# Packed attention heads on 64 rows of the array in place of 48 and 49

## The diff under test

The row of maxima moves from row 48 to row 63 of each half. The maxima pass takes 63 rows and the scores pass 64. Rows 48 to 62 are zero in `qp`, which a new fill of the whole tile sets once at the start, and one in `kp`, as they were. Two waits for the fills count to two.

```diff
+MAX_ROW = SPAN - 1
...
                     if bt.is_number(0):
-                        sp.wait_ge(sem("k_ones"), 1)
+                        sp.wait_ge(sem("k_ones"), 2)
...
                                 hd = GH * mg + i
-                                r = SPAN * (hd % 2) + PACK
+                                r = SPAN * (hd % 2) + MAX_ROW
                                 sp.dma_start(raw(qp[r:r + 1, hd // 2, :]).rearrange("p (a b) -> p a b", b=128),
                                              raw(nm3T[NC * i:NC * (i + 1), :])).then_inc(sem("nm3_row_in"), 16)
...
                     v.memset(t[:], 1.0).then_inc(sem("v_ones"), 1)
+                v.memset(raw(qp[:]), 0.0).then_inc(sem("k_ones"), 1)
                 v.memset(raw(kp[:]), 1.0).then_inc(sem("k_ones"), 1)
...
                     n, i, c, hh = tile
-                    m, rows = (GH * mg + i) // 2, slice(SPAN * (i % 2), SPAN * (i % 2) + PACK)
+                    m, rows = (GH * mg + i) // 2, slice(SPAN * (i % 2), SPAN * (i % 2) + MAX_ROW)
...
-                    pe.wait_ge(sem("k_ones"), 1)
+                    pe.wait_ge(sem("k_ones"), 2)
...
-                            rows = slice(SPAN * (i % 2), SPAN * (i % 2) + PACK + 1)
+                            rows = slice(SPAN * (i % 2), SPAN * (i % 2) + MAX_ROW + 1)
```

## The program it belongs to

```python
xn = group_norm(x, g1, beta1)                       # x: (8, 128, 32, 32)
q, k, v = split(einsum('oc,bchw->bohw', w_qkv, xn)) # 8 heads of 16 channels, N = 1024 points
attn = einsum('bhdi,bhdj->bhij', q, k) * clip(temperature, 1e-4, 10)
attn = softmax(attn, axis=-1)                       # 1024 x 1024 for each head and image
out  = einsum('bhdj,bhij->bhdi', v, attn)
x = x + einsum('oc,bchw->bohw', w_out, out) + b_out
y = group_norm(x, g2, beta2)
return x + mlp(y)                                   # 128 -> 32 -> 128, gelu
```

## Baseline

| | before |
|---|---|
| median of 3 runs | 1956.65 us (1952.14 to 1960.46) |
| profiled execution: time, span | 1940.89 us, 1939.1 us |
| granted TensorE clock, mean | 0.832 |
| TensorE busy | 1667.5 us (86%) |
| VectorE busy | 1053.8 us (54%) |
| ScalarE busy | 817.7 us (42%) |
| chain that ended last | PE 50%, issue 26%, DVE 8%, SyncE's queue 7%, ACT 4%, DMA 3% |

### One profiled run, no edit

One profiled execution on the slowest core, in us unless ns is written; L12 is line 12 of the kernel. 1 busy time (PEld: TensorE's weight loads), 2 busy tenths in 40 slices (PEclk: granted clock), 3 DMA queues, 4 the chain that ended last, 5 costly groups with the idle time before them and its releaser, 6 DMA issues.

```text
span 1939.1 us, 20839 instructions
## 1 busy us (share of the span) xinstructions
PE 1667.5 (86%) x6481; PEld 729.4 (38%) x6481; DVE 1053.8 (54%) x1902; ACT 817.7 (42%) x1514; POOL 218.7 (11%) x201
## 2 busy tenths in 40 slices
PE   6679779989899998999899998999899979976893
PEld 2335435433443344334343344334443334322220
DVE  3434575747367644757376644856376726475301
ACT  1013202556146632655146632655246614652650
POOL 5003002100220013000210013000210021000000
PEclk6778858999889887989789888988789878896855
DMA  2000112020210311030200321030200220202001
GB/s 48 22 22 6 25 24 50 6 50 17 59 20 1 77 38 35 7 77 2 60 20 2 77 44 31 6 77 12 49 18 16 51 48 19 62 12 48 23 1 34
DMA packets 34003, 62.94 MB, mean 32 GB/s; under 512 B 16022, under 2 KB 18270, under 8 KB 33888
## 3 DMA queue, kind: packets, MB, share of 16 engines
q1 hardware_dynamic: 32800, 60.97, 14.9%
q0 software_dynamic: 1088, 0.53, 0.3%
HBM read 18.56 MB, written 4.53 MB: 12 GB/s over the span
## 4 chain that ended last, share of the span: by engine, by line
PE 50%; issue 26%; DVE 8%; SPq 7%; ACT 4%; DMA 3%; POOL 2%; DVEq 0%; POOLq 0%; ACTq 0%
PE ps L1252 49%; DVE mx L1198 3%; DMA kp<-k3l 3%; SPq L631 3%; SPq L605 2%; ACT p L933 2%; SPq L652 1%; POOL x L737 1%; DVE x L1147 1%; DVE mv L1050 0%; POOL mv L730 0%; SPq L613 0%; DMA invw<-inverse_sums 0%; DVE mx L1194 0%; DVE x L1152 0%
## 5 line engine op out<-in xcount | busy, mean ns | idle before, releaser
L1198 DVE TENSOR_REDUCE mx<-ps 128x1 f32<-128x512 f32 x1024 | 645.0, 682 | 292.8 <-PE ps L1252 292.5
L933 ACT ACTIVATE p<-ps 128x512 f32<-128x512 f32 x1024 | 552.9, 601 | 358.3 <-PE ps L1252 356.1
L1252 PE MATMUL ps<-kp,qp 48*128 48x512 f32 x1024 | 439.6, 537 | 111.8 <-DMA kp<-k3l 83.7
L1252 PE MATMUL ps<-qp,kp 49*128 49x512 f32 x1024 | 410.0, 505 | 22.6 <-ACT p L933 17.9
L1252 PEld LDWEIGHTS ps<-qp,kp 49*128 49x128 f32 x1024 | 178.8, 207 | 369.9 <-ACT p L933 226.0
L1252 PE MATMUL ps<-p,vt 128*32 128x512 f32 x2048 | 309.7, 680 | 4.8 <-ACT p L933 4.2
L1252 PEld LDWEIGHTS ps<-kp,qp 48*128 48x128 f32 x1024 | 188.9, 214 | 232.7 <-issue 125.0
L898 ACT ACTIVATE p<-ps 128x512 f32<-128x512 f32 x128 | 76.4, 597 | 231.8 <-PE ps L1252 226.6
L1252 PE MATMUL ps<-p,vT 128*128 128x512 f32 x256 | 158.3, 715 | 0.0
L769 POOL TENSOR_TENSOR acc<-acc,p 128x512 f32<-128x512 f32 x96 | 123.6, 1287 | 179.2 <-ACT p L898 178.9
L1194 DVE TENSOR_REDUCE mx<-ps 128x1 f32<-128x512 f32 x128 | 85.8, 687 | 50.1 <-PE ps L1252 49.8
(11 more groups left out here) (187 smaller groups left out, 1458.8 us busy)
## 6 DMA issues: line engine op xcount, KB each, us to landing
qp<-q3h SPq DMA_DIRECT2D x128, 64.0 KB, 2.6
kp<-k3h SPq DMA_DIRECT2D x128, 64.0 KB, 2.5
xin<-in_x SPq DMA_DIRECT2D x8, 512.0 KB, 5.4
x<-inverse_sums SPq DMA_DIRECT2D x8, 512.0 KB, 3.6
acc<-inverse_sums SPq DMA_DIRECT2D x16, 256.0 KB, 3.6
qp<-q3l SPq DMA_DIRECT2D x64, 64.0 KB, 2.5
kp<-k3l SPq DMA_DIRECT2D x64, 64.0 KB, 2.6
x3a<-x SPq DMA_DIRECT2D x8, 512.0 KB, 4.1
```

The source lines that it names most:

```text
L933: a.activation(p3[:, s % 2, i, :], ps[:, SB + (u + 1) % 3, :], ACT.Exp).then_inc(sem("p3_ready"), 1)
L1198: v.tensor_reduce(mx3[:, i, c, h:h + 1], ps[:, bank, :], AX.X, ALU.max).then_inc(sem("mx3_ready"), 1)
L1252: return nc.tensor.matmul(o, l, r, start=start, stop=stop)
```

## Forecast, written ahead of the run

The prediction took the kernel to be bound by TensorE, busy 86% of the span, where the change acts. Less low clock gave 28 us and the fill nothing: 1957 - 28 = 1929 us, range 1875 to 1963.

## Timing with the edit

New time over old: 0.9882, so faster.

| | before | after |
|---|---|---|
| median of 9 runs each | 1960.46 us (1943.41 to 1988.38) | 1942.26 us (1914.78 to 1952.02) |
| ratio | | 0.9882, 95% interval 0.9839 to 0.9925 |
| profiled execution: time, clock | 1940.89 us, 0.832 | 1952.02 us, 0.831 |

The change makes the kernel about 1% faster. The ratio leaves out slower executions, four of the nine after among them, so it lies a little under that of the two medians, 1942.26 / 1960.46 = 0.991. The two profiled executions can't show the gain: the one of before is quicker than all nine timed ones, the one of after is the slowest of its nine. So the clock is compared over all executions, each of which lists its own mean. After the change it was 0.839 in the mean of nine; before it, 0.822 in the mean of the 17 executions that ran beside the first four experiments.

What follows compares the result with a forecast made beforehand.

Steps and rivals of the forecast that it cites:

- No matmul becomes shorter at a given clock: Heads' maxima and scores on TensorE: 2048 matmuls, means 537 and 505 ns, neither shorter nor longer at a given clock.
- Rows count for the clock, also rows of zeros: Heads' stretch after a tail: active rows suggested to count, a pair filling 127 of 128 rows instead of 97, clock returning sooner.
- Less time at the low level, 7 us per image, 56 us in all: TensorE in the heads' stretches: about 7 us less low clock per image, of some 650 us at the low level.
- Each us less at the low level gives back half a us: TensorE at half speed: each us less low clock returns half, so 3.5 us per image and 28 us over eight.
- The added fill costs nothing: VectorE at the start: one more 128x4096 fill, 3.47 us, ahead of 13.76 us idle, so nothing on the path.
- The strongest way to the other side: TensorE's clock heeds only streaming columns, whatever the rows: time stays at 1957 us; chance 0.38 for within half a per cent.

Runs made afterwards that it cites:

- the first four experiments: On the kernel before: the fill alone (ratio 0.9987), 33 and 34 rows (1.0685), 16 and 17 rows (1.1302); then the whole change again (0.9907).
- the zeros in the third product: The kernel before, 48 and 49 rows, with each packed head's third 16 rows (product of high and low part) sent from zeros: 1959.8 us, ratio 1.0005.

## Review

### Why the prediction was right

**The main cause.** The kernel is faster because TensorE's clock comes back sooner from its low level (0.50 of full speed) when the heads' matmuls take 63 and 64 rows of each half of the array: the mean granted clock over all executions went from 0.822 to 0.839 (0.837 when the change ran again), and the time from 1960 to 1942 us, a ratio of 0.9882 (0.9839 to 0.9925), 0.9907 when repeated. The new fill by itself left the clock at 0.822 and the time at a ratio of 0.9987, so the gain belongs to the rest of the change: the added rows, with the row of maxima moved behind them. Going the other way agrees: with the same matmuls on 33 and 34 rows the clock fell to 0.743 and the kernel took 2088 us; on 16 and 17 rows, 0.683 and 2220 us. These two kernels leave part of the sums out and take the exponential of a sixteenth of them. What the other data in the products with the values may add to the step from 48 to 33 rows was not separated; the step from 33 to 16 is between kernels of the same scale.

**No matmul becomes shorter at a given clock: right.** A load of weights took 182 ns at the fastest and a matmul 386 ns, with 33 rows as with 63, and the matmuls of the maxima that ran wholly at full clock took 460 and 457 ns in the mean. The Trainium skill says in "TensorE: Matmul & The Clock Gate", section "Step-by-step: what each phase is for", that the time to load weights follows the number of columns and that the rows do not matter for it; those 182 ns, the same with 33 rows as with 63, agree.

**Rows count for the clock, also rows of zeros: right.** This was the step on which the forecast hung, read from a stretch behind a tail (the MLP that ends an image) where TensorE was busy for the whole of two slices of 4 us and still granted 0.50, against one with matmuls of 128 rows where the grant rose sooner. The reading came out right, but with luck, for it was thin: the clock stayed low for 17 us in the stretch shown and 10 us in the other, yet behind four of the six tails of the same trace it was back after 10 to 14 us too. The runs show the step, not these two stretches. Two runs separate the rows that a matmul takes from what they hold. With 48 rows of which 16 were zero, the kernel took 1959.8 us, ratio 1.0005 (0.9962 to 1.0047), while leaving out about as many rows cost 6.9%. With the change's added rows filled with ones in place of zeros the ratio was 0.991 (0.9873 to 0.9947), the same gain. The Trainium skill, "TensorE: Matmul & The Clock Gate", section "What's actually happening", explains the clock by how busy TensorE has been of late. These traces show that being busy is not all of it: behind the tails the kernel with 33 rows kept TensorE busy for at least 23.19 of 24 us and had 0.50 to 0.57, the one with 63 rows for as little as 22.02 us and had 0.72 or 0.79.

**Less time at the low level, 7 us per image, 56 us in all: the size about right, its place in part.** The forecast gave no row from which the 7 us follow, so its nearness is partly luck. The time at the low level is 2 x (1 - mean clock) x time, since that level is half speed. Before, 2 x 0.178 x 1958 = 697 us; after, 2 x 0.161 x 1942 = 625 us, and 2 x 0.163 x 1942 = 633 us in the repetition: some 64 to 72 us less over all executions. In the 24 us behind the six tails, the three traces with 48 and 49 rows (before, the fill alone, the zeros in the third product) have a mean grant of 0.684 and the three with 63 and 64 rows 0.763, so 48 x 0.079 = 3.8 us less low clock in each, 23 us over six images, and half of what was forecast for each. These six traces as wholes have 685 and 636 us at the low level in the mean, 49 us apart, so the tails hold about half of what they save. Where the rest lies was not settled: the three traces with 48 and 49 rows alone run from 652 to 707 us.

**Each us less at the low level gives back half a us: the term that was mis-sized.** That would hold if TensorE's matmuls alone set the pace. Measured, 64 to 72 us less at the low level gave 16 to 18 us, a quarter; the means of all timed executions whose clock is listed, 58 with 48 and 49 rows and 25 with 63 and 64, are 1958.7 and 1939.1 us, with 69 us between them at the low level, which makes 0.29. The larger moves say a little more: 33 rows added 2 x 0.257 x 2088 - 697 = 376 us at the low level and 130 us of time (0.35), 16 rows 2 x 0.317 x 2220 - 697 = 710 us and 262 us (0.37). So do executions of the unchanged kernel among themselves: one with a clock of 0.828 took 1950 us, one with 0.814 took 1974 us, 63 us of low level for 24 us (0.38). A likely reason, which no run isolated, is that the rest of each us is covered by work that does not follow TensorE's clock: an exponential took 573 to 647 ns throughout the trace before, and the DMAs that stack the parts into `qp` and `kp` hold TensorE for 83.7 us before and 86.6 us after. So the forecast of 28 us less came out as 18 us.

**The added fill costs nothing: right.** By itself it left the kernel at 1961.57 us, ratio 0.9987 (0.9954 to 1.0019).

**The strongest way to the other side, a clock that heeds only that columns stream: false.** If that held, nothing would have changed. With the columns of all matmuls unchanged, the clock went from 0.822 to 0.839 with the rows alone, and fell to 0.683 on 16 and 17 rows.

**Why 15 rows more give 1% when 15 fewer cost 7%.** The traces suggest that little is left for these rows to gain. The clock falls about as often with any number of rows: 43 to 48 stretches at the low level in each of the eight traces. What differs is how long it stays down. Behind a tail it stays low for 10 to 14 us in all 18 stretches seen with 63 and 64 rows, for 10 to 31 us with 48 and 49, and for 20 us up to 178 us with 33. Over a third of the remaining low time lies where more rows brought little: in the first 250 us, before the heads begin (104 to 118 us of it), and in the last image, which has no other work beside it: from the start of its second group of heads on, some 110 us, the clock stayed at 0.50 before as in both traces of the change (with ones in the added rows it came back once, for 14 us). Most of the rest, some 40 us in each image, lies between two tails, before as after.

### What to carry to other kernels

Where matmuls use part of the array's rows and the granted clock is below 1.00 in stretches in which TensorE is busy throughout, rows of zeros up to the end of the half that the matmul has anyway cost no matmul time here and brought the clock back sooner. Turn less time at the low clock into time with care: here each us gave back 0.25 to 0.38 us. And compare the mean clock over many executions: the single profiled ones of before and after (0.832 and 0.831) had the difference the wrong way round.

### What the runs showed of the hardware

The dependence on rows was far steeper downwards than expected: a mean clock of 0.839, 0.822, 0.743 and 0.683 at 63, 48, 33 and 16 rows, where the last two kernels also take other values into the products behind the exponential. The clock also heeded zeros as it did data. The Trainium skill, "TensorE: Matmul & The Clock Gate", section "Architectural detail: the array is 16× 32×32, not 1× 128×128", describes the array as built of parts with 32 rows. By that, 33, 48 and 63 rows reach into the same two parts of a half, and yet the clock went from 0.743 to 0.822 and 0.839, so the rows themselves count and not only the parts.
